# Identity products on TensorE while it waits between layers and in grouped attention

**Trace summary.** One profiled execution on the slowest core, in us unless ns is written; L12 is line 12 of the kernel. 1 busy time (PEld: TensorE's weight loads), 2 busy tenths in 40 slices (PEclk: granted clock), 3 DMA queues, 4 the chain that ended last, 5 costly groups with the idle time before them and its releaser, 6 DMA issues.

```text
span 398.1 us, 4954 instructions
## 1 busy us (share of the span) xinstructions
PE 351.0 (88%) x1894; PEld 222.8 (56%) x1894; DVE 269.5 (68%) x334; ACT 198.3 (50%) x397; POOL 115.4 (29%) x97
## 2 busy tenths in 40 slices
PE   0784999999999989999899897899979698697996
PEld 0432444553556656556566585787323476585885
DVE  2756046947887999998971887685721798765282
ACT  2970034169999687677621554363021476430160
POOL 3500000023999888889900000002000000400000
PEclk9997799999999999999999989699999899669899
DMA  6999987744003020253138798298999991000001
GB/s 260 421 423 376 391 342 266 272 133 185 2 0 107 2 81 26 105 198 126 53 115 331 268 421 340 68 358 327 413 423 370 428 420 62 2 2 0 2 2 53
DMA packets 12824, 81.33 MB, mean 204 GB/s; under 512 B 2094, under 2 KB 2350, under 8 KB 3519
## 3 DMA queue, kind: packets, MB, share of 16 engines
q1 hardware_dynamic: 11614, 78.23, 50.6%
q10 hardware_dynamic: 1154, 2.70, 2.0%
q0 software_dynamic: 32, 0.07, 0.0%
HBM read 80.34 MB, written 0.52 MB: 203 GB/s over the span
## 4 chain that ended last, share of the span: by engine, by line
PE 57%; DVE 15%; POOL 10%; issue 7%; DMA 6%; ACT 3%; POOLq 0%; SPq 0%; DVEq 0%; ACTq 0%
PE psum L1012 10%; PE psum L965 9%; PE psum L1132 6%; PE psum L1235 6%; DMA ring<-in_ctx 6%; PE psum L1088 5%; POOL arena L618 5%; PE psum L931 4%; PE psum L972 4%; PE psum L1156 3%; PE psum L1344 2%; DVE arena L1578 2%; POOL arena L621 2%; PE psum L1379 2%; POOL plain L618 2%
## 5 line engine op out<-in xcount | busy, mean ns | idle before, releaser
L768 ACT ACTIVATE arena<-arena 128x126 f32<-128x126 f32 x256 | 76.5, 389 | 9.7 <-DVE arena L1578 9.3
L1012 PE MATMUL psum<-ring,hT 128*128 128x512 f32 x128 | 63.6, 627 | 0.8 <-issue 0.8
L1578 DVE TENSOR_TENSOR_SCAN arena<-arena,psum 128x1024 f32<-128x1024 f32 x24 | 54.2, 2272 | 3.2 <-PE psum L1088 3.0
L618 POOL TENSOR_TENSOR arena<-arena 128x1024 f32<-128x1024 f32 x20 | 47.2, 2360 | 5.4 <-DVE arena L1578 5.4
L1621 DVE TENSOR_TENSOR rounded<-ring,rounded 128x2048 fp32r<-128x2048 f32 x16 | 36.5, 2285 | 10.4 <-ACT rounded L795 10.4
L1132 PEld LDWEIGHTS psum<-arena,ident 128*128 128x128 f32 x292 | 35.6, 192 | 13.8 <-issue 10.0
L795 ACT ACTIVATE rounded<-ring 128x2048 fp32r<-128x2048 f32 x16 | 30.6, 1912 | 21.9 <-PE psum L972 14.0
L558 POOL TENSOR_TENSOR small<-small 128x1 f32<-128x1 f32 x6 | 3.3, 554 | 127.0 <-DVE small L1402 127.0
L1012 PEld LDWEIGHTS psum<-ring,hT 128*128 128x128 f32 x128 | 23.3, 199 | 29.1 <-issue 29.1
L1132 PE MATMUL psum<-arena,ident 128*128 128x128 f32 x292 | 37.3, 278 | 1.6 <-POOL arena L621 1.6
L1088 PE MATMUL psum<-plain 64*128 64x512 f32 x128 | 36.1, 641 | 1.7 <-DVE arena L1578 1.4
(11 more groups left out here) (207 smaller groups left out, 579.4 us busy)
## 6 DMA issues: line engine op xcount, KB each, us to landing
ring<-in_w_in SPq DMA_DIRECT2D x16, 1024.0 KB, 7.5
ring<-in_ctx SPq DMA_DIRECT2D x13, 1024.0 KB, 10.0
ring<-in_w_out SPq DMA_DIRECT2D x8, 1024.0 KB, 4.8
ring<-in_ctx_t SPq DMA_DIRECT2D x7, 1024.0 KB, 5.1
ring<-in_w_base SPq DMA_DIRECT2D x4, 1024.0 KB, 4.8
ring<-in_x_wk SPq DMA_DIRECT2D x4, 1024.0 KB, 7.7
ring<-in_a_wo SPq DMA_DIRECT2D x4, 1024.0 KB, 9.4
ring<-in_x_wq SPq DMA_DIRECT2D x3, 1024.0 KB, 8.9
```

The lines of the kernel that those rows point to most:

```text
L618: pool.tensor_tensor(state[s % STATES], state[s % STATES], c, ALU.mult).then_inc(prod_ready, 1)
L768: last = act.activation(to, of, ACT.Exp, scale=a_par[:, k, state_no:state_no + 1])
L1012: last = pe.matmul(psum[:, proj_bank(j), :], hT[:, k, :], slot(w_in + u)[:, k % UK, :], start=(k == 0), stop=(k == KT - 1))
L1578: dve.tensor_tensor_scan(state[s % STATES], dA[:, s % 3, :], psum[:, p:p + 2, :].rearrange("p a b -> p (a b)"), 0.0, ALU.mult, ALU.add).th ...
```

**Timings so far.**

| | before |
|---|---|
| time, median of 3 | 400.17 us |
| the profiled execution: time / span | 399.9 / 398.1 us |
| mean granted TensorE clock | 0.949 |
| granted clock at 34 to 38, 346 to 352.5, 368.45 to 370.2 us | 0.52, 0.50, 0.57 |
| transposes at 368.45 after 3.15 us idle, then 32 products | 1.79, 8.35 us |
| PE busy | 351.0 us (88%) |
| VectorE, ScalarE, GpSimd busy | 269.5, 198.3, 115.4 us |
| chain that ended last: PE, VectorE, GpSimd, DMA | 57%, 15%, 10%, 6% |

**Reference program.**

```python
x = x + fake_quant(ln(x)) @ fake_quant(ctx)            # 0: quantized product
x = x + mamba(ln(x), W_in, conv, Wx, Wdt, A, D, W_out) # 1: selective scan, 2048 channels, 16 states
x = x + base(ln(x)) + lora_top2_of_8(ln(x))            # 2: dense layer with routed LoRA
q = ln(x) @ Wq.T + bq; k = ctx @ Wk.T + bk             # 3: cross attention over ctx
x = x + softmax(q @ k.T / 32) @ ctx
x = x + grouped_attention(ln(x), Wq, Wk, Wv) @ Wo      # 4: 32 heads on 8 key heads, RoPE, causal
x = x + down(gelu(up(ln(x)[:, perm])))[:, unperm]      # 5: 16 blocks of 64 -> 256 -> 64
```

**Patch.** A helper `idle_products(bank, count)` issues `count` fp32 matmuls of the 128x128 identity by itself into a PSUM bank whose content nobody reads at that time. It has no wait and no signal of its own. It is called at thirteen places, once per pass where a place stands in a loop, each ahead of a point where TensorE waits: 80 products in all. No other instruction is changed.

```diff
+            def idle_products(bank, count):
+                for _ in range(count):
+                    pe.matmul(psum[:, bank, 0:P], ident[:, :], ident[:, :], start=True, stop=True)
...
+            idle_products(4, 17)
             transpose_h(1)
...
                 pe.matmul(psum[:, nh, :], ones_row, b_base[:, UN * nh:UN * nh + UN], start=True, stop=False)
+                idle_products(3, 2)
             transpose_h(2)
...
+            idle_products(3, 11)
             transpose_h(3)
...
+            idle_products(5, 7)
             for half in range(2):
                 pe.wait_ge(prob_ready, half + 1)
...
+            idle_products(5, 12)
             transpose_h(4)
...
+            idle_products(5, 2)
             pe.wait_ge(qrot_ready, 2)
             transpose4(4, qrot, UN, aqT_psum)
+            idle_products(5, 2)
             pe.wait_ge(aqT_ready, 2)
...
+            idle_products(7, 8)
             turn_prob(0)
+            idle_products(7, 2)
             turn_prob(1)
             pe.wait_ge(vdup_in, 32)
             weighted_values(0)
+            idle_products(7, 1)
             turn_prob(2)
             weighted_values(1)
+            idle_products(7, 1)
             turn_prob(3)
             weighted_values(2)
+            idle_products(4, 2)
             pe.wait_ge(attn_ready, 1)
...
+            idle_products(0, 11)
             transpose_h(5)
```

**Forecast.** Gaps are bound by the layer norm on VectorE and GpSimd, so only TensorE's clock afterwards can change. Weighted terms 2.5 + 1.6 + 2.1 + 0.7 + 0.4 + 2.1 = 9.4, less 0.7, give 8.7: 391.5 us, range 386.5 to 397.5.

**Effect.** Run time went down by 2.4%.

The changed kernel takes 389.8 us (median of 4 runs, 389.18 to 391.07) where the one before takes 399.46 (397.13 to 401.21). The ratio is 0.9755 with a 95% interval of 0.9719 to 0.979. The profiled execution has a span of 388.5 us (before: 398.1) and a mean granted TensorE clock of 0.996 (before: 0.949).

What follows compares the result with a forecast made beforehand.

Steps and rivals of the forecast that it cites:

- The cost of a product: Filler in every gap: a 128x128 identity product takes 1.78 / 16 = 0.11 us at full clock.
- After 2.31 us the clock stays up: Gap at 292: after 2.31 us idle TensorE stays at 1.00 of its clock, so a gap below that is harmless.
- First gap: At 35.75: 17 products turn 4.96 us idle into about 3.1; kept clock returns 4.2 us, perhaps even odds.
- Fourth layer: At 250: transposes, split products and second parts at full clock return 3.1 us, weighted 2.5.
- Grouped attention: From 344: transposes and small products at full clock, less ScalarE's copies and filler, save 3 us at 0.7.
- Sixth layer: At 368: a kept clock returns 0.9 and 1.05, together 1.9 us, weighted 1.6.
- Third layer: At 228.6: two pairs of products fill only 0.45 us; kept clock returns 1.9 us at less than even odds.
- Fifth layer: At 313: a gain of 0.5 us, weighted 0.4, as the product behind waits for rounding by ScalarE and VectorE.
- Filler in the way: Filler products delaying other work cost some 0.7 us overall; those placed inside attention add about 0.1 us each.
- The way to the other side: Clock falls anyway in the remaining gaps, attention's products take 0.22 us each before ready work: about 401 us.

**Why the prediction was right, and which of its steps were wrong.**

**The main cause: the clock behind the gaps, not the gaps.** The prediction said that the norm between layers sets the length of each gap and that only the clock afterwards can change. So it was. The granted clock rose from 0.949 to 0.996 of 2.4 GHz as the mean of the run, and the time fell from 399.46 to 389.8 us; the waits for the norm kept their length. The run that settles it has the same 80 products, with the same columns, over one row of the identity and not 128: TensorE was busy from 30 to 36 us without a break, the clock fell to half all the same, and the kernel took 405.5 us, 1.7% more than without any products. It is the work in the array that holds the clock here, and not that the engine is occupied. Which part of that work counts (the rows of the product, the weights loaded for it, or the values that aren't zero) wasn't separated.

**The cost of a product was wrong by a factor of two.** The prediction took 0.11 us, from sixteen matmul rows of the scan over 1.78 us. Those sixteen are eight products: an fp32 product stands in the trace as two matmul instructions. Seventeen products took 4.06 us, 0.24 each. The Trainium skill (FP8 and Floating Point Precision, TensorE Precision Notes) has true fp32 make four passes through the array. The trace agrees, if a pass takes a cycle for each column: 1.78 us for sixteen instructions of 128 columns is 0.111 each, 267 cycles at 2.4 GHz and so about two passes, and each product has two such instructions. The error helped the change, and that was luck: the gaps of 3.15 us were filled to 0.69 and not to 1.9, the first one of 4.96 to 0.97 and not to 3.1. With about half the products at these places, which leaves the idle time that the prediction reckoned with, the kernel took 394.5 us, and the first gap and one of three others lost the clock.

**"After 2.31 us the clock stays up" was one draw of a lottery.** The prediction read a harmless length of gap out of one row. The same gap of 2.31 us, at the same place with the same work around it, cost 1.7 us in the profiled run of two other kernels (5.35 us for sixteen matmul instructions that take 3.65). With the counts halved, 1.8 to 1.9 us stayed idle in three gaps, of which two kept the clock and one lost it. One and the same program varies too: the kernel before took 397.1 us in some runs, at a mean granted clock of 0.961, and 401.3 in another, at 0.940. The Trainium skill (TensorE: Matmul & The Clock Gate, What's actually happening) says that what the gate looks at is "free-running" and doesn't reset with the kernel. These runs fit it and don't prove it: the length of the gap is the same in them, what became of the clock is not, and no trace here shows what the gate looked at.

**The sum was near, by terms that missed both ways and so in part by luck.** Weighted, the prediction counted 8.7 us; the spans of the two profiled executions differ by 9.6.

- First gap: 4.2 at even odds, so 2.1; measured 3.7. The odds were too low, since 0.97 and not 3.1 us stayed idle. The size was a little high, as eight transposes at full clock take 1.11 us and not 0.88.
- Fourth layer: 3.1 at 0.8, so 2.5; measured 1.5. TensorE at full clock then waits 0.60 us for the low part of the next unit, which VectorE had made under the slow products before. This is the wait that the sum left out.
- Grouped attention: 3 at 0.7, so 2.1; measured 3.3 between the two traces, and 3.4 when the products there alone were taken out of the changed kernel. The mechanism was the one named: sets of four transposes in 0.60 to 0.66 us and not 1.1, sets of small products in 0.67 and not 1.08. ScalarE's copies took back the first saving, as said (two sets of transposes begin 1.32 us apart in both traces).
- Sixth layer: 1.9 at 0.8, so 1.6; measured 1.2. The transposes took 1.11 and not 0.88 us, and TensorE then waits 0.32 us for the copy of `hT`.
- Third layer: 1.9 at less than even odds, so 0.7; measured -0.2. The four products there took up the 1.24 us of waiting and 0.24 more. In the profiled run the clock fell there although TensorE was busy, more than half of the time with products over one row (eight transposes in 1.92 us). In the profiled run of the kernel without the products in attention it held (1.05 us).
- Fifth layer: 0.4; measured 0.3. TensorE then waits 1.66 us for the low part that VectorE makes, as the prediction said it would.
- Filler in the way: 0.7 was taken off, and 0.1 us for each product inside attention. It cost more: one product between two sets there delays the next set by 0.32 to 0.33 us and two by 0.55, together 1.2, besides the 0.24 in the third layer. The 3.3 us that attention won are net of it.

**The way to the other side.** The prediction named 401 us for the case of a clock that falls anyway and filler at half clock in front of ready work. The products over one row made just that happen, and it cost more than was said: 405.5 us. Eight of them took 3.78 us at half clock, where the full ones took 2.05: 0.47 us each, and not the 0.22 that the halved cost of a product had led to.

**What to carry to other kernels.**

Where TensorE waits for a short chain on other engines and the stretch behind it is bound by TensorE, fill the gap with products over all 128 rows and read the gain behind the gap: here 3.7 us from 17 fp32 products at the first gap and 3.3 from 18 in attention. Size the filler from its own rows in a trace (0.24 us for an fp32 128x128 product, two instructions), leave as little idle as the wait allows, and don't take one gap that did no harm for a safe length. Fill all the gaps together: with the first alone filled the kernel stood at a ratio of 0.9969, and in its profiled run a later unfilled gap gave 1.7 of the 3.7 us back.

**What the runs showed of the hardware that was not expected.**

- A TensorE that was busy for six microseconds without a break, nearly all of it with matmuls over one row of 128, was granted 0.76 of its clock over them and 0.50 right behind. In the grouped attention of the kernel before it was busy for all of 6.5 us (346 to 352.5) with transposes and small products of 64 rows, and was granted 0.50 throughout. The busy share in a profile doesn't tell whether the clock holds.
- Behind the same gap of 2.31 us the granted clock was 1.00 in one run and 0.57 in another. The kernel before ranged from 397.08 to 401.34 us in 19 runs, the changed one from 389.18 to 391.07 in 4. That fewer chances to lose the clock also narrow the spread fits these numbers, and wasn't tried by itself.
- A gap filled to 0.97 us of idle kept the clock in three profiled runs (twenty matmul instructions in 8.82 us) and lost some of it in a fourth (10.52). Whether a filler that leaves no idle time would always hold it stays open.
